# A 3x3 convolution by Winograd F(2,3) down the rows, in groups of four samples

## The edit

The 3x3 convolution becomes F(2,3) down the rows: from rows d0 to d3 of the padded input the four points d1 + d2, d2 - d1, d0 - d2 and d1 - d3 are made, from the three rows of taps the sums g0 + g1 + g2, g0 - g1 + g2, and g0 and g2; each point is one bank, three taps wide, and two output rows are put together from the four banks (the halves of the first two are taken by the engines that read the banks). It works on four samples at once (a quad) with 7 x 56 columns. `h1` is now plain float32 with two zero rows, written by ScalarE with the samples innermost; the points are split into high part and remainder. One tile, `f_room`, holds f of both norms and the points. The ring has four slots in place of five, the sums of the taps are made by GpSimd at the start, and the first layer of four samples stands ahead of the first `conv1`. The order of every engine is written anew per quad.

```diff
+GROUP = 4
+ROW = GROUP * SIDE
+TILES = SIDE // 2
+POINTS = (1, 2, 0, 3)
+PT = len(POINTS)
+QUAD = TILES * ROW
...
+        f_room = sb("f_room", [P, 2, 2, CJ, 2, S], F32R)
+        w1 = sb("w1", [P, 2, W1], F32R)
+        w2 = sb("w2", [P, 2, PT, MC, 3 * MID], F32R)
+        w3 = sb("w3", [P, 2, W3], F32R)
...
+        h1 = sb("h1", [P, MC, SIDE + 2, SIDE, GROUP])
+        h2_parts = sb("h2_parts", [P, 2, MC, GROUP, S], F32R)
...
+        def room_of(pair):
+
+            return (pair + 1) // 2 % 2
+
+        def f_of(n, part):
+            return f_room[:, room_of(n // 2), n % 2, :, part]
+
+        def points_of(q, k, part):
+
+            cols = PT * QUAD
+            at = (2 * k + part) * cols
+            whole = f_room[:, room_of(2 * q)].rearrange("p s j a n -> p (s j a n)")
+            return whole[:, at:at + cols].rearrange("p (i y c) -> p i y c", i=PT, c=ROW)
 
         def f_signals(norm, n, half=1):
...
+            def w2_sums_of(k):
+
+                pool.wait_ge(w2_loaded[k], 16)
+                if k == 0:
+                    pool.wait_ge(w1_lo, 1)
+                g0, g1, g2 = w2_raw[k]
+                for at in pieces_of(3 * MID, 2):
+                    nc.gpsimd.tensor_tensor(w2_ends[k][:, at], g0[:, at], g2[:, at], ALU.add).then_inc(w2_sums, 1)
+                for half, at in enumerate(pieces_of(3 * MID, 2)):
+                    pool.wait_ge(w2_sums, 6 * k + half + 1)
+                    nc.gpsimd.tensor_tensor(w2_sum[k][:, at], w2_ends[k][:, at], g1[:, at], ALU.add
+                                            ).then_inc(w2_sums, 1)
+                    nc.gpsimd.tensor_tensor(w2_ends[k][:, at], w2_ends[k][:, at], g1[:, at], ALU.subtract
+                                            ).then_inc(w2_sums, 1)
...
+                if norm == 0 and n >= 4:
+
+                    q = (n // 2 - 2) // 2
+                    act.wait_ge(filled[BANKS - 1], uses1(q) + 1 if n // 2 % 2 == 0 else uses2(q, 1) + 1)
...
+            def square1(q, i, m):
+
+                bank = bank1(i, m)
+                act.wait_ge(filled[bank], uses1(q) + 1)
+                if q == 0 and i == 0 and m == 0:
+                    act.wait_ge(w1_lo, 1)
+                at = h1[:, m, 1:1 + SIDE].rearrange("p y x s -> p (y x) s")[:, :, 2 * i:2 * i + 2]
+                nc.scalar.activation(at.rearrange("p n s -> p s n"),
+                                     conv_ps[bank][:, 0:2 * S].rearrange("p (s n) -> p s n", s=2),
+                                     ACT.Square, bias=1.0).then_inc(emptied[bank], 1)
+                if q == 0 and i == 0 and m == 0:
+                    act.wait_ge(bn_chain, 9)
+                act.wait_ge(emptied[bank], uses1(q) + 1)
+                nc.scalar.activation(at, at, ACT.Identity, bias=bn_shift[:, m:m + 1], scale=bn_scale[:, m:m + 1]
+                                     ).then_inc(affine[0], 1)
...
+            def points_hi_of(q, k, half):
+                act.wait_ge(points_made, 4 * q + 2 * k + half + 1)
+                i = slice(2 * half, 2 * half + 2)
+                nc.scalar.activation(points_of(q, k, 0)[:, i].rearrange("p i y c -> p i (y c)"), z[:, i], ACT.Copy
+                                     ).then_inc(points_hi, 1)
...
+            def first_point(q, m):
+
+                act.wait_ge(filled[0], uses2(q, m) + 1)
+                if m == 0:
+                    act.wait_ge(points_lo, 4 * q + 4)
+                else:
+                    act.wait_ge(h2_lo_done, 3 * q + 1)
+                nc.scalar.activation(z[:, 2], conv_ps[0][:, 0:QUAD], ACT.Copy, scale=0.5).then_inc(emptied[0], 1)
...
+            def square2(q, m, odd):
+
+                act.wait_ge(emptied[2 + odd], uses2(q, m) + 1)
+                rows = h2_plain.rearrange("p (s y a x) -> p s y a x", s=GROUP, a=2, x=SIDE)[:, :, :, odd]
+                nc.scalar.activation(rows, z[:, odd].rearrange("p (y x s) -> p s y x", x=SIDE, s=GROUP), ACT.Square,
+                                     bias=1.0).then_inc(squared2, 1)
+                done = 4 * q + 2 * m + odd + 1
+                act.wait_ge(squared2, done)
+                whole = h2_plain.rearrange("p (y a x) -> p y a x", a=2, x=SIDE)[:, :, odd]
+                nc.scalar.activation(whole, whole, ACT.Identity, bias=bn_shift[:, MC + m:MC + m + 1],
+                                     scale=bn_scale[:, MC + m:MC + m + 1]).then_inc(affine[1], 1)
...
+            def points_of_rows(q, k, half):
+
+                dve.wait_ge(affine[0], 4 * q + k + 3)
+                if q == 0 and k == 0:
+                    dve.wait_ge(edges_zeroed, 1)
+                    dve.wait_ge(w2_lo, PT + 1)
+
+                if k == 0:
+                    after(dve, added, 2 * CJ * q and 2 * CJ * q - (2, 0)[half])
+                else:
+                    dve.wait_ge(points_lo, 4 * q + half + 1)
+                d = [h1[:, k, i:i + SIDE - 1:2].rearrange("p y x s -> p y (x s)") for i in range(4)]
+                to = z[:, :].rearrange("p i (y c) -> p i y c", c=ROW)
+                if half == 0:
+                    nc.vector.tensor_tensor(to[:, 0], d[1], d[2], ALU.add)
+                    nc.vector.tensor_tensor(to[:, 1], d[2], d[1], ALU.subtract).then_inc(points_made, 1)
+                else:
+                    nc.vector.tensor_tensor(to[:, 2], d[0], d[2], ALU.subtract)
+                    nc.vector.tensor_tensor(to[:, 3], d[1], d[3], ALU.subtract).then_inc(points_made, 1)
...
+            def points_lo_of(q, k, half):
+                dve.wait_ge(points_hi, 4 * q + 2 * k + half + 1)
+                i = slice(2 * half, 2 * half + 2)
+                hi, lo = (points_of(q, k, part)[:, i].rearrange("p i y c -> p i (y c)") for part in range(2))
+                nc.vector.tensor_tensor(lo, z[:, i], hi.bitcast(F32), ALU.subtract
+                                        ).then_inc(points_lo, 1)
...
+            def halves(q, m):
+
+                dve.wait_ge(emptied[0], uses2(q, m) + 1)
+                dve.wait_ge(filled[1], uses2(q, m) + 1)
+                if m == 0:
+                    dve.wait_ge(points_lo, 4 * q + 3)
+                else:
+                    dve.wait_ge(squared2, 4 * q + 2)
+                nc.vector.scalar_tensor_tensor(z[:, 0], conv_ps[1][:, 0:QUAD], 0.5, z[:, 2], ALU.mult, ALU.add)
+                nc.vector.scalar_tensor_tensor(z[:, 1], conv_ps[1][:, 0:QUAD], -0.5, z[:, 2], ALU.mult, ALU.add
+                                               ).then_inc(emptied[1], 1)
...
+            def rows_of(q, m, odd):
+                dve.wait_ge(emptied[1], uses2(q, m) + 1)
+                dve.wait_ge(filled[2 + odd], uses2(q, m) + 1)
+                nc.vector.tensor_tensor(z[:, odd], z[:, odd], conv_ps[2 + odd][:, 0:QUAD],
+                                        ALU.subtract if odd else ALU.add).then_inc(emptied[2 + odd], 1)
...
+            def conv2(q, m, i, ks=range(MC)):
+
+                for k in ks:
+                    if q == 0 and m == 0:
+                        pe.wait_ge(w2_lo, PT * k + i + 1)
+                    if k == 0:
+                        after(pe, emptied[i], uses2(q, m))
+                    if m == 0 and i % 2 == 0:
+                        pe.wait_ge(points_lo, 4 * q + 2 * k + i // 2 + 1)
                     for dx in (1, 0, 2):
                         left, right = max(1 - dx, 0), SIDE - max(dx - 1, 0)
-                        to = conv_ps[bank][:, 0:2 * S].rearrange("p (y c) -> p y c", c=ROW)[
-                            :, top:bottom, 2 * left:2 * right]
-                        for i, (w, f) in enumerate(PRODUCTS):
-                            last = nc.tensor.matmul(to, w2[w][:, k, 3 * dy + dx, m * P:(m + 1) * P],
-                                                    h1[f][:, k, top + dy - 1:bottom + dy - 1,
-                                                          2 * (left + dx - 1):2 * (right + dx - 1)],
-                                                    start=(k == 0 and dy == 1 and dx == 1 and i == 0),
-                                                    stop=(k == MC - 1 and dy == 2 and dx == 2 and i == 2))
-                if k == MC - 1 and 2 in dys:
-                    last.then_inc(filled[bank], 1)
...
+                        to = conv_ps[i][:, 0:QUAD].rearrange("p (y c) -> p y c", c=ROW)[
+                            :, :, GROUP * left:GROUP * right]
+                        for w, f in PRODUCTS:
+                            last = nc.tensor.matmul(to, w2[:, w, i, k, dx * MID + m * P:dx * MID + (m + 1) * P],
+                                                    points_of(q, k, f)[:, i, :, GROUP * (left + dx - 1):
+                                                                       GROUP * (right + dx - 1)],
+                                                    start=(k == 0 and dx == 1 and (w, f) == PRODUCTS[0]),
+                                                    stop=(k == MC - 1 and dx == 2 and (w, f) == PRODUCTS[-1]))
+                if MC - 1 in ks:
+                    last.then_inc(filled[i], 1)
```

(125 more changed lines are left out.)

719 lines of the change are left out of this document (412 added, 307 removed).

## The program it belongs to

```python
def _L0(feature):                               # B, K=1024, 14, 14;  S = 196
    f = feature.reshape(B, K, S)
    sq = sum(f * f, axis=1)
    d2 = maximum(sq[:, :, None] + sq[:, None, :] - 2.0 * einsum('bks,bkt->bst', f, f), 0)
    D_ = sqrt(d2) * gauss_dist(14)
    D = D_ / sum(D_, axis=1).reshape(B, S, 1)
    M = ones((B, S, 1)) / S
    # up to 10 steps M = D @ M, stopped once mean|newM - M| < 1e-4
    return M.reshape(B, 1, 14, 14) * feature

def _L1(x, ...):                                # kerv(x, w) = (conv(x, w) + 1) ** 2
    h = bn1(kerv(x, w1, padding=0))             # 1x1, 1024 -> 256
    h = bn2(kerv(h, w2, padding=1))             # 3x3,  256 -> 256
    h = bn3(kerv(h, w3, padding=0))             # 1x1,  256 -> 1024
    return h + x

x = x + _L0(group_norm(x))                      # 32 groups
x = x + _L1(group_norm(x), ...)
```

## The kernel as it stood

| what | value |
|---|---|
| profiled execution, its own time | 402.83 us |
| its span (slowest core) | 401.1 us |
| spans of the eight cores | 397.9 to 401.1 us, granted clock 0.968 to 0.974 |
| TensorE busy | 361.0 us, 90% |
| VectorE busy | 268.6 us, 67% |
| ScalarE busy | 223.2 us, 56% |
| GpSimd busy | 119.8 us, 30% |
| first matmul of the first `conv1` | at 47.41 us |

### Profiler output for the unedited kernel

The page is one execution under the profiler, slowest core; times in us unless marked ns, Lnnn a source line. Parts: engine busy times, 40 slices in busy tenths (PEclk is TensorE's granted clock), DMA queues, the critical chain, the costliest instruction groups (busy, mean ns, idle before and its releaser), DMA issues.

```text
span 401.1 us, 6009 instructions; the slowest of 8 cores (397.9 to 401.1 us)
## 1 busy us (share of the span) xinstructions
PE 361.0 (90%) x2192; PEld 358.0 (89%) x2192; DVE 268.6 (67%) x689; ACT 223.2 (56%) x345; POOL 119.8 (30%) x161
## 2 busy tenths in 40 slices
PE   0272399899999999999999999999999999999995
PEld 0272399799999999999999999999999999999995
DVE  4869895749955896759855895669755854392104
ACT  1634895456565745764754755663666561583113
POOL 0045079306500390009200560029000740048000
PEclk9995599899999999999999999999999999999999
DMA  7970404401600044003500040004000210004004
GB/s 196 335 264 18 143 10 154 145 16 51 242 30 0 2 164 160 0 2 135 187 1 2 0 163 0 2 1 162 0 2 0 85 77 2 0 2 161 2 0 160
DMA packets 8525, 30.82 MB, mean 77 GB/s; under 512 B 816, under 2 KB 2224, under 8 KB 8112
## 3 DMA queue, kind: packets, MB, share of 16 engines
q1 hardware_dynamic: 8496, 30.44, 21.5%
HBM read 17.59 MB, written 12.85 MB: 76 GB/s over the span
## 4 chain that ended last, share of the span: by engine, by line
PE 87%; DVE 6%; ACT 3%; DMA 2%; issue 1%; SPq 1%; DVEq 0%; ACTq 0%
PE conv_ps L942 37%; PE conv_ps L960 16%; PE conv_ps L914 12%; PE gram_ps L842 6%; PE conv_ps L919 6%; PE corner_ps L847 4%; PE gram_ps L855 2%; DVE x_ring L617 2%; DMA x_ring<-x 2%; PE gram_ps L857 1%; DVE d L694 1%; PE stat_ps L899 1%; PE gram_ps L865 1%; PE corner_ps L872 0%; PE gram_ps L881 0%
## 5 line engine op out<-in xcount | busy, mean ns | idle before, releaser
L942 PE MATMUL conv_ps<-h_parts,w_hi 128*128 128x364 f32 (+2 forms) x576 | 149.2, 341 | 0.0
L334 POOL TENSOR_SCALAR x_ring<-x_ring,u_scale,u_shift 128x196 f32<-128x196 f32 x128 | 95.4, 760 | 25.7 <-DVE fb_lo L666 25.6
L942 PEld LDWEIGHTS conv_ps<-h_parts,w_hi 128*128 128x128 f32 x576 | 102.1, 191 | 0.0
L942 PE MATMUL conv_ps<-h_parts,w_lo 128*128 128x364 f32 (+2 forms) x288 | 96.3, 334 | 0.0
L960 PE MATMUL conv_ps<-h_parts,w_both 128*128 128x392 f32 x384 | 71.4, 342 | 0.7 <-DVE h_parts L720 0.7
L960 PEld LDWEIGHTS conv_ps<-h_parts,w_both 128*128 128x128 f32 x384 | 68.1, 188 | 1.5 <-DVE h_parts L720 1.4
L319 POOL TENSOR_TENSOR u_scale<-scale,ones 128x2 f32<-128x2 f32 x8 | 1.6, 197 | 180.4 <-DVE scale L654 180.4
L942 PEld LDWEIGHTS conv_ps<-h_parts,w_lo 128*128 128x128 f32 x288 | 55.1, 191 | 0.0
L446 ACT ACTIVATE z<-conv_ps 128x392 f32<-128x392 f32 x32 | 16.4, 512 | 51.2 <-PE conv_ps L919 32.8
L720 DVE TENSOR_TENSOR h_parts<-z,h_parts 128x392 fp32r<-128x392 f32 x32 | 19.3, 602 | 35.9 <-ACT h_parts L459 35.7
L469 ACT ACTIVATE z<-conv_ps 128x392 f32<-128x392 f32 x64 | 31.6, 500 | 20.1 <-PE conv_ps L960 14.1
(11 more groups left out here) (109 smaller groups left out, 513.1 us busy)
## 6 DMA issues: line engine op xcount, KB each, us to landing
x_ring<-x SPq DMA_DIRECT2D x14, 784.0 KB, 7.6
out<-x_ring SPq DMA_DIRECT2D x14, 784.0 KB, 3.7
x_ring<-weights SPq DMA_DIRECT2D x1, 2304.0 KB, 20.0
x_ring<-weights SPq DMA_DIRECT2D x2, 1024.0 KB, 15.9
x_ring<-x SPq DMA_DIRECT2D x4, 392.0 KB, 6.0
out<-x_ring SPq DMA_DIRECT2D x4, 392.0 KB, 2.6
const<-consts SPq DMA_DIRECT2D x1, 132.0 KB, 7.2
const<-consts SPq DMA_DIRECT2D x1, 64.0 KB, 5.1
```

Source lines behind the costliest of these rows:

```text
L334: last = nc.gpsimd.tensor_scalar(at[:, j], at[:, j], u_scale[:, n % 2:n % 2 + 1], u_shift[:, n % 2, j:j + 1], ALU.mult, ALU.add)
L942: last = nc.tensor.matmul(to, w2[w][:, k, 3 * dy + dx, m * P:(m + 1) * P], h1[f][:, k, top + dy - 1:bottom + dy - 1, 2 * (left + dx - 1):2 ...
```

## Measured

Change in run time: -3.7%.

The kernel got faster: 387.87 us, the median of four runs, three of them at 387.4 to 388.1 us. The ratio to the kernel before is 0.9627, with a 95% interval of 0.9599 to 0.9655. The profiled execution took 387.43 us, with spans of 383.7 to 385.6 us.

A forecast was written before the change was run, and what follows sets the result against it. The prediction took TensorE as the bound, with VectorE becoming as full. Start 65, three full quads 246 and last quad 65 us gave 376 us, plus some 7 us for joins and the end: 383 us, 80% range 367 to 403 us.

The forecast's parts named there:

- The matmuls (46 us forecast): 3x3 convolution: 576 matmuls instead of 864 save 5.7 us a pair, 46 us in all, if TensorE stays the bound.
- A full quad (four samples) at 82 us: Middle of the kernel: TensorE and VectorE, both full in fixed orders, wait for each other, so 82 us, not 76.
- the work added to it: VectorE, per quad: additions for the points, remainders and operations taking points back, less the old remainders: 11.6 us.
- The last quad at about 65 us: End of the kernel: the last quad, without a next one's first layer, takes about 65 us.
- The start at 65 us: Before the first 1x1 convolution: both pairs' first layers and more GpSimd weight work move its beginning from 47.4 to 65 us.
- The 7 us for joins: Some 7 us for the end and waits at the joins: one room for f and the points, four banks.
- The bad case of the prediction: VectorE's and ScalarE's chains around the points stall TensorE 10 us or more every quad, start 75 us: about 418 us.

## Looking back

### Why the prediction was nearly right, and where it missed

**Main cause.** The kernel is faster because the 3x3 convolution runs 576 matmuls instead of 864. With 288 matmuls put back and nothing else changed the kernel took 436.8 us in place of 387.7 us. That gain of 49 us is cut to 15 us (402.8 to 387.4 us in the profiled executions), above all by a start that is 31.9 us longer: the first 1x1 convolution begins at 79.35 us, before the change it began at 47.41 us.

**The matmuls (46 us forecast): right.** The prediction took 5.7 us a pair of samples from the old durations. Putting 72 matmuls into each quad (four samples) back cost 12.3 us a quad, 6.2 us a pair.

**A full quad (four samples) at 82 us, because TensorE and VectorE are both full: right in kind, 2.8 us too much.** It takes 79.2 us, where the kernel before needed 87.8 us for four samples. In one such quad TensorE is busy for 76.8 us and VectorE for 73.8 us of 79.4 us. The forecast for TensorE was 76 us, and for VectorE some 76.6 us: the work added to it was put at 11.6 us a quad and came to about 9 us (64.5 us of 88 us before). How close the two are shows from both sides. With a third of the 3x3 matmuls taken out the quad still lasted 78.7 to 78.9 us on a core whose granted clock was 0.98, TensorE now idle for 7 us, of which 5.4 us ended with an operation of VectorE. With the remainders of the points nearly left out, 3 us of VectorE's work, the kernel took 386.4 us, 1.3 us less. So relieving either engine alone gives next to nothing in a full quad, though adding to TensorE costs in full. With both relieved two quads took 77.0 us, at a granted clock of 1.00, and 78.2 us, at 0.98. What holds them there was not tried. The clock is a part of it, as the 1.2 us between the two suggest, and the rest may be the chain on which TensorE, VectorE and ScalarE hand work to one another.

**The last quad at about 65 us: right.** With no first layer of a next quad beside it, it took 66.5 us: from its first matmul of the 1x1 convolution at 319.1 us to the end at 385.6 us. Here, where VectorE has little to do, fewer matmuls did pay: with a third of the 3x3 matmuls taken out it fell from 66.6 to 60.0 us on one core.

**The start at 65 us: the step that failed.** The first 1x1 convolution began at 79.35 us (47.4 us before). The prediction named the two reasons, both pairs' first layers ahead of it and GpSimd's larger work on the weights, but gave them 18 us together, where they cost 32 us. Two things were missed.

The larger one is the chain. A first layer goes from engine to engine in small steps, and the second pair's stands behind the first pair's. With the first pair's 1x1 convolution put ahead of the second pair's first layer, it began at 51.3 us, 3.9 us later than before the change, so 28 of the 31.9 us come with the second pair's first layer ahead of it. That order did not shorten the start: the second pair's 1x1 convolution came at 95.6 instead of 90.05 us, and the kernel took 395.2 us.

The other one is inside that chain: GpSimd does not work beside VectorE, but at its cost. Steps of 0.25 us of VectorE took 1.00 us, as long as one of GpSimd's. With GpSimd's work on the 3x3 weights left out the first 1x1 convolution began at 71.8 us and the kernel took 380.1 us, so that this work costs 7.6 us; a part of that the kernel before paid too, where one operation of VectorE took 6.02 us beside one of GpSimd and 1.78 us right behind it. The Trainium skill, page "SBUF — State Buffer", section "Who interferes with whom", says that a VectorE instruction with two inputs in SBUF, or in a two-port mode, and a GpSimd instruction that reads SBUF block one another for a whole instruction; the trace agrees (0.17 us became 0.92 us beside a GpSimd step of about 1 us).

TensorE's clock was low in the longer start: between 60 and 79 us TensorE was busy for 5.0 of 19 us and granted 0.50, and the first 16 matmuls took 5.11 us where the next 16 took 3.04 us; the kernel before had a granted clock of 0.50 from 40 to 47 us as well. What this costs the chain was not tried.

**The 7 us for joins:** there is no such sum beside the 79.2 us. That 383 us came so near to 387.9 us is in part luck, as the misses cancel: by spans the start is 14.4 us over, three full quads are 6.2 us under (239.8 us from 79.35 to 319.1 us, with the 0.50 clock of the first matmuls in them, for 246 us), the last quad is over by 1.5 us, and 7 us of joins are under. The bad case of the prediction, a start of 75 us and 10 us of stall at every quad for about 418 us, does not add up from its own terms (383 + 10 + 3 x 10 gives 423 us); the start did come out worse than in it, at 79.35 us, but TensorE was idle for only 2.6 us a quad.

### What to carry to other kernels

A change that halves the steps of a pipeline by making each twice as large pays once, at the start, for filling it: count what stands ahead of the first large matmul as a chain of latencies with the durations of the start, not as sums of busy time. Once a second engine is as full as the first, further savings on either one are worth next to nothing (48 matmuls of TensorE taken from a quad, 8.4 us of its work, gave 0.4 us), while additions to the first still cost in full. Work given to GpSimd at the start is not free while VectorE's small steps are on the chain: here it cost 7.6 us.

### What the runs showed of the hardware

- In the two kernels with a third of the 3x3 matmuls left out the granted clock fell inside the full quads, in two ways. On the cores with the highest mean clock it dipped to the lower level (1.2 GHz) in most quads, after a wait of TensorE, and such a quad then had 0.98 or less; the kernels with all matmuls kept 1.00 in their full quads. On other cores it was 0.81 over long stretches, on one of them from 140 to 260 us without a change, and from 230 to 260 us TensorE was busy there without a break:

```profile
180.00:260.00 80.00, 76.01 (x419) 73.81 (x418) 72.52 (x183) 55.21 (x83) 31.20 (x35) 0.81 0.26 92
```

The second way is not shown to come from the waits: the kernel after, whose TensorE waits for 2.6 us a quad, had mean clocks of 0.79 and 0.86 on the cores of one die in two of its five executions. The cores with it had the longest spans and set the 389 us of both kernels.
- In the 3x3 convolution of the new kernel six matmuls of 364 columns, as 7 rows of 52, took 1.00 us from the first start to the start of what follows (from 181.18 us), 0.167 us each, and three of 392 columns right behind them 0.54 us, 0.181 us each. Before the change three of 364 columns as 14 rows of 26 took 0.53 us (from 249.96 us), 0.177 us each, and three as 13 rows of 28 took 0.50 us (from 250.49 us), 0.167 us each.
- Steps of VectorE on 68x68 elements took 0.25 us alone and 1.00 us beside GpSimd; those drawn out in these traces are the ones with two inputs in SBUF and the plain `TENSOR_SCALAR`.
